# All 64 projections during the neighbour search, kept as plain f32; one VectorE instruction ends each mixed batch

**Profile.** One profiled execution on the slowest core, in us unless ns is written; L12 is line 12 of the kernel. 1 busy time (PEld: TensorE's weight loads), 2 busy tenths in 40 slices (PEclk: granted clock), 3 DMA queues, 4 the chain that ended last, 5 costly groups with the idle time before them and its releaser, 6 DMA issues.

```text
span 402.2 us, 11269 instructions
## 1 busy us (share of the span) xinstructions
PE 359.5 (89%) x3254; PEld 239.6 (60%) x3254; DVE 197.8 (49%) x615; ACT 231.4 (58%) x446; POOL 298.8 (74%) x300
## 2 busy tenths in 40 slices
PE   1399999999999989652689999999999999999996
PEld 0378878788787868541545555555555555544442
DVE  5888878887787864899772222222222222100001
ACT  2999889898898742895564434433333334433330
POOL 0799999999999976476637977777777777754442
PEclk9999999999999989998599999999999999999999
DMA  6443342243232050000000746354544546476643
GB/s 215 157 137 128 108 153 104 104 145 116 104 115 93 1 205 7 0 2 2 2 1 33 230 157 208 117 197 134 179 155 157 160 153 178 135 255 200 198 150 137
DMA packets 26449, 50.61 MB, mean 126 GB/s; under 512 B 1728, under 2 KB 1856, under 8 KB 26432
## 3 DMA queue, kind: packets, MB, share of 16 engines
q1 hardware_dynamic: 26432, 50.40, 38.2%
HBM read 33.62 MB, written 16.78 MB: 125 GB/s over the span
## 4 chain that ended last, share of the span: by engine, by line
PE 82%; DVE 11%; ACT 3%; DMA 2%; issue 2%; SPq 0%; DVEq 0%
PE gram L991 10%; PE gram L993 10%; PE gram L992 10%; PE gram L893 9%; PE bank L862 7%; PE gram L898 5%; PE gram L900 5%; PE cross L895 4%; PE own_bank L993 3%; PE own_bank L991 3%; PE own_bank L992 3%; PE bank L931 2%; PE bank L932 2%; PE bank L933 2%; DMA x_ring<-in_x_dram 2%; DVE an_hi L665 2%
## 5 line engine op out<-in xcount | busy, mean ns | idle before, releaser
L333 POOL TENSOR_TENSOR parts<-wide,parts 128x512 f32 (+1 forms) x64 | 75.8, 1186 | 47.1 <-ACT parts L439 47.1
L343 POOL TENSOR_TENSOR h_ring<-h_ring,x_ring 128x512 f32<-128x512 f32 x62 | 78.5, 1267 | 24.5 <-ACT h_ring L467 24.5
L439 ACT ACTIVATE parts<-wide 128x512 f16<-128x512 f32 (+1 forms) x64 | 43.0, 675 | 78.5 <-DVE wide L823 78.5
L823 DVE TENSOR_TENSOR wide<-bank,node_norm 128x512 f32<-128x512 f32 x44 | 30.3, 691 | 109.8 <-PE bank L933 109.8
L893 PE MATMUL gram<-parts 128*128 (+4 forms) x256 | 77.3, 303 | 1.1
L302 POOL TENSOR_TENSOR parts<-wide,parts 128x512 f32 (+1 forms) x64 | 74.1, 1160 | 5.3 <-ACT parts L390 5.3
L297 POOL TENSOR_TENSOR squares_lo<-squares 128x512 f16<-128x512 f32 x64 | 66.6, 1041 | 11.8 <-ACT squares L384 11.8
L991 PE MATMUL gram<-an_hi,parts 128*128 128x512 f16 x180 | 68.2, 379 | 0.0
L992 PE MATMUL gram<-an_hi,parts 128*128 128x512 f16 x180 | 68.2, 379 | 0.0
L993 PE MATMUL gram<-an_lo,parts 128*128 128x512 f16 x180 | 68.2, 379 | 0.0
L895 PE MATMUL cross<-parts 128*128 (+1 forms) x256 | 56.6, 221 | 0.0
(11 more groups left out here) (153 smaller groups left out, 643.6 us busy)
## 6 DMA issues: line engine op xcount, KB each, us to landing
x_ring<-in_x_dram SPq DMA_DIRECT2D x63, 512.0 KB, 4.0
out_dram<-h_ring SPq DMA_DIRECT2D x31, 512.0 KB, 3.0
x_ring<-in_x_dram SPq DMA_DIRECT2D x2, 256.0 KB, 2.8
out_dram<-h_ring SPq DMA_DIRECT2D x2, 256.0 KB, 2.1
w<-in_adj_dram SPq DMA_DIRECT2D x1, 64.0 KB, 6.3
bias_t<-in_L_gnn_bias_dram SPq DMA_DIRECT2D x1, 0.5 KB, 6.4
```

What stands on the lines that cost most here:

```text
L333: nc.gpsimd.tensor_tensor(parts[:, b, 1, :], wide[:, k], parts[:, b, 0, :], ALU.subtract).then_inc(xw_lo, 1)
L343: nc.gpsimd.tensor_tensor(y, y, x_ring[:, u, j, :], ALU.add).then_inc(added, 1)
```

**Starting point.**

| what | value |
|---|---|
| timed runs, median (lowest to highest) | 404.56 us (403.48 to 405.82) |
| profiled execution, own time | 404.17 us |
| profiled execution, span | 402.2 us |
| TensorE matmul busy | 359.5 us (89%) |
| GpSimd busy | 298.8 us (74%) |
| ScalarE busy | 231.4 us (58%) |
| VectorE busy | 197.8 us (49%) |
| chain that ended last, by engine | TensorE 82%, VectorE 11%, ScalarE 3%, DMA 2%, issue 2% |
| TensorE busy, 180 to 190 us / 190 to 200 us | 2.53 / 5.80 of 10 us |
| granted TensorE clock, 180 to 190 us / 190 to 200 us | 0.89 / 0.50 |
| TensorE busy, 250 to 300 us, 300 to 350 us | 50.00 of 50 us each |

**Reference program.**

```python
xn = transpose(relu(layernorm(x)), (2, 0, 1))            # node, batch, feature
x_norm = xn / max(norm(xn, axis=-1, keepdims=True), 1e-12)
mean_sim = einsum('nbl,mbl->nm', x_norm, x_norm) / B     # 512 x 512
A = mean_sim where it is among the k = 153 largest of its row (self left out), else 0
deg = A.sum(axis=0); dinv = where(deg > 0, rsqrt(deg), 0)
An = dinv[:, None] * A * dinv[None, :]
xw = einsum('nbl,lo->nbo', xn, weight)
x = x + transpose(einsum('sd,sbl->dbl', An, xw) + bias, (1, 2, 0))
```

**Modification.** Every projection now runs on TensorE during the search (the constants `PROJECTED_*` and `COPIED_*` place the search's own small steps among them), through four PSUM banks. ScalarE copies each unscaled to SBUF as f32, into the bytes of the same batch's two f16 parts. In the second half VectorE scales four batches ahead of the mix, ScalarE and GpSimd split as before, and VectorE ends a mixed batch with one instruction (scale, then add x); ScalarE has added the bias to x, a pair at a time. GpSimd adds no x any more, and ScalarE scales the norms. The largest weight is found some steps earlier, and the first two projections stand ahead of the last two similarity steps. The list below is cut.

```diff
-    EARLY = 20
-    EARLY_FLAG, EARLY_KEPT, EARLY_DEG, EARLY_ROW = 15, 13, 17, 18
-    EARLY_STD = 2
-    EARLY_AN = 18
-    MADE = (20, 20, 21, 22, EARLY + 4)
+    FIRST = 2
+    PROJECTED_FLAG, PROJECTED_DEG, PROJECTED_ROW = 40, 45, 48
+    COPIED_STD, COPIED_DEG, COPIED_AN, COPIED_HI = 5, 45, 52, 62
+    AHEAD = 4
...
+        norm_scale = cross[:, 2 * P:4 * P].rearrange("p (b c) -> p b c", c=NC)
+        def project_bank(b):
+            return bank[b % 2] if b < 4 else (bank[0], bank[1], gram[0], gram[2])[b % 4]
+        def xw_whole(b):
+            return parts[:, b].rearrange("p h n -> p (h n)").bitcast(f32)
...
-            pool.wait_ge(norm_kept, NG)
-            nc.gpsimd.tensor_scalar_mul(node_norm[:], node_norm[:], NORM_SCALE).then_inc(norm_scaled, 1)
...
-            def add_x(b, i):
-                u, j = (i // G) % NS, i % G
-                if j == 0:
-                    pool.wait_ge(x_again[u], (b - u * G) * 2 + 16)
-                pool.wait_ge(scaled, b + 1)
-                y = h_ring[:, u, j, :]
-                nc.gpsimd.tensor_tensor(y, y, x_ring[:, u, j, :], ALU.add).then_inc(added, 1)
-            for b in range(EARLY):
-                if b == EARLY_KEPT:
-                    for i in range(2):
-                        pool.wait_ge(kept_first, i + 1)
-                        nc.gpsimd.tensor_tensor(adjacency_lo[:, i], adjacency[:, i], upper_half(adjacency, i),
-                                                ALU.subtract).then_inc(kept_split, 1)
-                xw_lo_part(b, b % 4)
-            with pool.Fori(0, 5) as p:
-                for i in range(8):
-                    xw_lo_part(p * 8 + i + EARLY, (i + EARLY) % 4)
-                    add_x(p * 8 + i, i)
-            for b in range(40, B - G):
-                if b + EARLY < B:
-                    xw_lo_part(b + EARLY, (b + EARLY) % 4)
-                add_x(b, b)
+            for i in range(2):
+                pool.wait_ge(kept_first, i + 1)
+                nc.gpsimd.tensor_tensor(adjacency_lo[:, i], adjacency[:, i], upper_half(adjacency, i),
+                                        ALU.subtract).then_inc(kept_split, 1)
+            with pool.Fori(0, B // 4) as p:
+                for i in range(4):
+                    xw_lo_part(p * 4 + i, i)
...
+            def keep_xw(b):
+                act.wait_ge(xw_ready, b + 1)
+                nc.scalar.activation(xw_whole(b), project_bank(b)[:], ACT.Copy).then_inc(xw_kept, 1)
+            def xw_hi_part(b, k):
+                act.wait_ge(xw_wide, b + 1)
+                nc.scalar.activation(parts[:, b, 0, :], wide[:, k], ACT.Copy).then_inc(xw_hi, 1)
+            for b in range(FIRST):
+                keep_xw(b)
...
-            def early_scale(b):
-                act.wait_ge(xw_ready, b + 1)
-                if b >= 4:
-                    act.wait_ge(xw_lo, b - 3)
-                for c in range(NC):
-                    last = nc.scalar.activation(wide[:, b % 4, c * P:(c + 1) * P], bank[b % 2][:, c * P:(c + 1) * P],
-                                                ACT.Copy, scale=node_norm[:, b, c:c + 1])
-                last.then_inc(early_wide, 1)
...
+            act.wait_ge(norm_kept, NG)
+            act.wait_ge(lower_full, 2)
+            nc.scalar.activation(norm_scale, node_norm[:], ACT.Copy, scale=NORM_SCALE).then_inc(norm_scaled, 1)
+            for b in range(4, B):
+                if b == COPIED_STD:
...
+                if COPIED_AN <= b < COPIED_AN + NC:
+                    act.wait_ge(an_wide, b - COPIED_AN + 1)
+                    nc.scalar.activation(an_hi[:, b - COPIED_AN], sim[:, b - COPIED_AN],
+                                         ACT.Copy).then_inc(an_hi_ready, 1)
+                if b >= COPIED_HI:
+                    xw_hi_part(b - COPIED_HI, (b - COPIED_HI) % 4)
+                keep_xw(b)
+            for b in range(B - COPIED_HI, AHEAD):
+                xw_hi_part(b, b % 4)
+            def bias_x(g, u):
+                act.wait_ge(x_again[u], (g - u) * 4 + 16)
+                last_x = x_ring[:, u].rearrange("p g n -> p (g n)")
+                nc.scalar.activation(last_x, last_x, ACT.Identity, bias=bias_t[:]).then_inc(x_biased, G)
+            def second_half(g, i):
+                for j in range(G):
+                    xw_hi_part(g * G + j + AHEAD, (i * G + j + AHEAD) % 4)
+                bias_x(g + 1, (i + 1) % NS)
+            act.wait_ge(s_w_in, 32)
+            bias_x(0, 0)
+            with act.Fori(0, 7) as p:
+                for i in range(NS):
+                    second_half(p * NS + i, i)
+            for g in range(28, NG):
+                for b in range(g * G + AHEAD, min(g * G + AHEAD + G, B)):
+                    xw_hi_part(b, b % 4)
+                if g + 1 < NG:
+                    bias_x(g + 1, (g + 1) % NS)
...
             def scale_by_norm(b, i):
-                dve.wait_ge(xw_ready, b + 1)
-                dve.wait_ge(xw_lo, b - 3)
+                dve.wait_ge(xw_kept, b + 1)
+                if i >= 4:
+                    dve.wait_ge(xw_lo, b - 3)
                 nc.vector.tensor_tensor(
-                    wide[:, i % 4].rearrange("p (c l) -> p c l", c=NC), bank[i % 2][:].rearrange("p (c l) -> p c l", c=NC),
-                    node_norm[:, b, :].unsqueeze(2).to_broadcast([P, NC, P]), ALU.mult).then_inc(xw_wide, 1)
-            with dve.Fori(EARLY // 4, B // 4) as p:
-                for i in range(4):
-                    scale_by_norm(p * 4 + i, i)
-            dve.wait_ge(x_again[NS - 1], 16 * (NG // NS))
-            last_x = x_ring[:, NS - 1].rearrange("p g n -> p (g n)")
-            nc.vector.tensor_scalar(last_x, last_x, bias_t[:], None, ALU.add).then_inc(x_biased, 1)
-            dve.wait_ge(x_biased, 1)
-            dve.wait_ge(stored[NS - 1], 16 * (NG // NS - 1))
-            for j in range(G):
-                dve.wait_ge(mixed, B - G + j + 1)
-                nc.vector.scalar_tensor_tensor(out=h_ring[:, NS - 1, j], in0=mix_bank[(B - G + j) % MIX_BANKS][:],
-                                               scalar=out_scale[:], in1=x_ring[:, NS - 1, j], op0=ALU.mult,
-                                               op1=ALU.add).then_inc(last_added, 1)
+                    wide[:, i % 4].rearrange("p (c l) -> p c l", c=NC), xw_whole(b).rearrange("p (c l) -> p c l", c=NC),
+                    norm_scale[:, b, :].unsqueeze(2).to_broadcast([P, NC, P]), ALU.mult).then_inc(xw_wide, 1)
+            def scale_and_add(b, i, done=added):
+                u, j = (i // G) % NS, i % G
+                if j == 0:
+                    dve.wait_ge(x_biased, b + G)
+                    if i >= NS * G:
+                        dve.wait_ge(stored[u], (b - u * G) * 2)
+                dve.wait_ge(mixed, b + 1)
+                nc.vector.scalar_tensor_tensor(out=h_ring[:, u, j], in0=mix_bank[i % MIX_BANKS][:],
+                                               scalar=out_scale[:], in1=x_ring[:, u, j], op0=ALU.mult,
+                                               op1=ALU.add).then_inc(done, 1)
+            def second_half(b, i):
+                scale_by_norm(b + AHEAD, i + AHEAD)
+                scale_and_add(b, i)
+            for b in range(AHEAD):
+                scale_by_norm(b, b)
+            for b in range(8):
+                second_half(b, b)
+            with dve.Fori(1, 7) as p:
+                for i in range(8, 16):
+                    second_half(p * 8 + (i - 8), i)
+            for b in range(56, B):
+                if b + AHEAD < B:
+                    scale_by_norm(b + AHEAD, b + AHEAD)
+                scale_and_add(b, b, last_added if b >= B - G else added)
...
+            def project(b):
+                if b >= 8:
+                    pe.wait_ge(xw_kept, b - 3)
+                elif 2 <= b < 6:
+                    pe.wait_ge(xw_kept, b - 1)
+                to = project_bank(b)
+                for c in range(NC):
+                    nodes = slice(c * P, (c + 1) * P)
+                    nc.tensor.matmul(to[:, nodes], parts[:, b, 0, nodes], w_hi[:], start=True, stop=False)
+                    nc.tensor.matmul(to[:, nodes], parts[:, b, 0, nodes], w_lo[:], start=False, stop=False)
+                    last = nc.tensor.matmul(to[:, nodes], parts[:, b, 1, nodes], w_hi[:], start=False, stop=True)
+                last.then_inc(xw_ready, 1)
             pe.wait_ge(wide_ready, B)
-            pe.wait_ge(w_max_ready, 1)
-            nc.tensor.matmul(bank[1][:, 0:P], w_t[:, 0:1].to_broadcast([P, P]), ident[:], is_transpose=True,
-                             start=True, stop=True).then_inc(w_row_ready, 1)
+            pe.wait_ge(w_split_ready, 1)
+            for b in range(FIRST):
+                project(b)
             first_half(NG + 4, NG + 4)
...
-                if 2 <= i < EARLY + 2:
-                    pe.wait_ge(early_wide, b - 1)
-                elif i >= 2:
-                    pe.wait_ge(xw_wide, b - 1 - EARLY)
...
-            for b in range(1, EARLY_FLAG):
```

(144 more changed lines are left out.)

**Effect.** The kernel now needs 6.6% less time.

The kernel after takes 377.62 us (median of 4 runs, 377.06 to 378.21), the kernel before beside it 404.02 us: a ratio of 0.9345, 95% interval 0.9322 to 0.9369. The profiled execution after has a span of 375.2 us, 27.0 us less than before.

What follows compares the result with a forecast made beforehand. TensorE was taken to bound the second half, before and after the change. First mix at 211 us, 166 us of mixing and 3 us of last add and store make a 380 us span, time about 382 us; 8 in 10 between 376 and 391.

Steps and rivals of the forecast that it cites:

- The price of the projections: Second half: 44 projections of twelve matmuls, 0.67 us a batch, 29.5 us in all, which the change takes out.
- TensorE was to stay the bound: Mixing: of every 2.6 us VectorE has 0.69 + 0.68 us, ScalarE about 1.3, GpSimd 1.19, so TensorE still bounds.
- The rival: Mixing: VectorE's instructions at 1.42 us beside GpSimd, VectorE bounds at 3.0 us a batch, kernel 408 us; slower by over 0.5%: 0.03.
- The reason given: Mixing, against the slow-VectorE case: GpSimd works only 1.19 us of each batch, so it can hardly slow both VectorE instructions.
- The search was to get some 4 us faster: Search: without GpSimd's splits beside it, VectorE's f32 steps of 1.42 us come nearer 0.68 us, some 4 us gained.
- the first mix at about 211 us: Start of the mixing: at about 211 us, 7 to 8 us later than before, with the search's 4 us gain counted.
- The hand-over behind the degree row: Between degree row and first mix: sixteen projections, 11 us, with four an_hi copies and first splits among ScalarE's copies.
- not at 166: Search: 60 projections, 40 us of TensorE, and ScalarE copies of about 0.6 us keep both nearly full from 166 us on.

**Why the prediction was right, and which step was off.**

The main cause of the measured outcome is that TensorE bounded the second half and 44 projections left it for a stretch in which TensorE had been partly idle: the mixing went from 195.4 to 165.9 us. With 44 such projections put back between the mixes the kernel took 406.6 us. With the projections moved and the old end of a batch kept it took 378.5, and with the new end alone it stayed at 404.3.

The forecast was 382 us, between 376 and 391; the kernel took 377.6 us, and the steps below come out as follows.

- The price of the projections was put at 29.5 us. The stretch shrank by 29.5 us, and putting them back lengthened the span by 29.5.
- TensorE was to stay the bound with VectorE ending each batch. It was busy in 40.00 of 40 us between 260 and 300 us. VectorE's two instructions of a batch took 0.68 and 0.75 us (0.69 and 0.68 were forecast), ScalarE's share came to about 1.2 us (1.3). The rival, both VectorE instructions slowed to 1.42 us by GpSimd, did not happen. The reason given, that GpSimd works too little to slow both, was not the whole of it: with GpSimd busy 92% of the time the scaling still took 0.69 us. Each of the two has one operand in PSUM, where the step of 1.42 us had both in SBUF; that this makes the difference was not tested.
- The search was to get some 4 us faster without GpSimd beside it. It became 4.5 us shorter between the last similarity matmul and the degree row. The traces show the shorter steps, and one like step with and without GpSimd beside it in the same kernel (1.45 and 0.74 us); no run put GpSimd's work back there.
- The step that failed in size is the first mix at about 211 us, 7 to 8 us later than before. It came at 206.0, 2.4 us later. The hand-over behind the degree row was about as dear as argued: 11 us of projections and ScalarE's work among them were forecast, 13.2 us were measured, 9.0 more than before. But TensorE was free for its last 60 projections at 162.3 us and not at 166, a start that the prediction gave without working it out; 3.7 of the 5 us lie in it. About 1.9 us of these are chance: the one profiled execution on which the forecast was built ended its first half at 162.0 us, and another execution of the same first half ended it at 160.1. The rest, about 1.8 us, matches the price of three VectorE copies of 128x2 elements, which the change drops there and the prediction left out of its sum. The first of them lasted 5.00 us in the kernel before, beside a busy GpSimd, and TensorE waited 1.88 us for the step behind it. With these copies put back the kernel took 379.75 us, 2.1 us more.

The Trainium skill, page "SBUF — State Buffer", section "Who interferes with whom", states that a VectorE copy can run in a mode that takes the port pair it shares with GpSimd, that whoever issues first then has the pair for the whole instruction while the other blocks, and that an instruction with two SBUF inputs contends with a GpSimd instruction that reads SBUF. The traces agree that both kinds are held up beside GpSimd: 5.00 us against 0.17 for the copy, 1417 against 747 ns for the search's step with two SBUF inputs. The copy was held longer than one GpSimd instruction beside it lasts, 5.00 us against at most 1.17, which goes beyond that statement. Whether that pair is the cause was not isolated; the runs show the coincidence with GpSimd and the price.

**What to carry to other kernels.**

Where one engine is full in one stage and idles in another, work that can move is worth its whole duration, less what the hand-over grows by; here 29.5 us less 9.0. Check the engine that takes the results in the meantime (a ScalarE copy of 0.60 us against 0.67 us of matmuls) rather than the busy share of the whole span. An instruction is not cheap because it is small: look for short VectorE copies beside a GpSimd without gaps, and move or drop them. A start time read from one execution can carry that execution's own luck, here 1.9 us; read a second one before a sum is built on it.

**What the hardware showed that was not expected.**

A VectorE copy of 128x2 f32 elements lasted 5.00 us (4.79 us when put back into the kernel after), through four GpSimd instructions of 128x512 in a row, and not only until the first of them ended. Small VectorE steps with an operand in PSUM took 0.16 us beside the same row.

In the kernel before, TensorE's wait of 1.88 us at 142 us goes with a mean granted clock of 0.83 from 140 to 150 us, part of the time at the lower of its two levels (1.2 and 2.4 GHz). With the new end alone, whose first half is the same code, a wait of 1.88 us at the same place left the clock at 1.00, and so did one of 1.83 us with the copies put back into the kernel after. So the wait alone does not decide it, and what does stays open.
